# The last expert of the second pair of rows as two one-row items, in new engine orders

### What does this kernel compute?

```python
logits = xf @ Wr + br
topv, _ = lax.top_k(logits, TOPK)
thresh = topv[:, TOPK - 1:TOPK]
masked = jnp.where(logits >= thresh, logits, -jnp.inf)
weights = jax.nn.softmax(masked, axis=-1)
h = jax.nn.gelu(jnp.einsum('td,edh->eth', xf, W1) + b1[:, None, :], approximate=False)
expert_out = jnp.einsum('eth,ehd->etd', h, W2) + b2[:, None, :]
out = jnp.einsum('etd,te->td', expert_out, weights)
...
x = _layernorm(x + _L0_ffn_ref(x, ...), axis=-1)
```

### What does the change do?

Expert 7 of the second unit becomes two items, (4, 6, 7) with row 2 and (6, 8, 7) with row 3. `N_ITEMS` is 18, and what held for the last item (own banks, statistics right after each tile's `combine`, VectorE making two of four `low` parts) now holds for the last two. Each of the two has 256 token columns in `fc1`, `gelu`, `high` and `low` where the old item had 512. All four orders are new lists. Before the first `fc1`, VectorE's list no longer has `out_q:1` but one more `wlow`; ScalarE's has all eight `whigh` (fp16 parts of the weights) before or next to the first `gelu`, where five stood there; TensorE's `warm` count is 136 and was 140. Cut to its core:

```diff
--- before.py
+++ after.py
@@ -93,11 +93,13 @@
 SPLIT_FROM = 5
 
 
-ITEMS = [(0, 2, 0), (2, 4, 0)] + [(0, 4, e) for e in range(1, EXPERTS)] + [(4, 8, e) for e in range(EXPERTS)]
+ITEMS = [(0, 2, 0), (2, 4, 0)] + [(0, 4, e) for e in range(1, EXPERTS)] + [(4, 8, e) for e in range(EXPERTS - 1)] + [(4, 6, EXPERTS - 1), (6, 8, EXPERTS - 1)]
 
 BY_ROW = 2
 
 N_ITEMS = len(ITEMS)
+
+ENDING = N_ITEMS - 2
 
 COUNT0 = tuple(sum(t1 - t0 for t0, t1, _ in ITEMS[:n]) for n in range(N_ITEMS + 1))
 
@@ -147,7 +149,7 @@
 
 def lo_on_pool(n, c):
 
-    return c < 3 and n < N_ITEMS - 1 or c < 2
+    return c < 3 and n < ENDING or c < 2
 
 
 def made_by(where, n, c):
@@ -161,60 +163,63 @@
...
 ORDER = {
     "PE": """
...
-        scores:1 attend:0 warm:1 turn:1 warm:2 attend:1 warm:3 out_q:1 x2:0 warm:2 fc1:0:0 fc1:0:1 warm:1 x2:1
...
-        fc2:14:2 fc2:14:3 fc1:16:2 fc1:16:3 fc2:15:0 fc2:15:1 fc2:15:2 fc2:15:3 fc2:16:0 fc2:16:1 fc2:16:2 fc2:16:3""",
...
+        turn:0 scores:1 attend:0 warm:2 turn:1 warm:2 attend:1 warm:1 x2:0 warm:3 fc1:0:0 fc1:0:1 fc1:0:2 x2:1
+        warm:4 fc1:0:3 fc1:1:0 fc1:1:1 router:0 fc2:0:0 out_q:1 fc1:1:2 fc1:1:3 fc2:0:1 fc1:2:0 res:1 fc1:2:1
...
+        fc1:16:1 fc2:14:2 fc1:16:2 fc2:14:3 fc1:16:3 fc1:17:0 fc2:15:0 fc2:15:1 fc2:15:2 fc1:17:1 fc2:15:3 fc1:17:2
+        fc1:17:3 fc2:16:0 fc2:16:1 fc2:17:0 fc2:17:1""",
     "ACT": """
...
-        high:14:3 gelu:15:1 gelu:15:2 high:15:0 high:15:1 gelu:15:3 high:15:2 gelu:16:0 gelu:16:1 high:15:3
-        high:16:0 high:16:1 gelu:16:2 gelu:16:3 high:16:2 high:16:3""",
...
+        high:15:3 gelu:16:2 gelu:16:3 high:16:0 high:16:1 high:16:2 high:16:3 gelu:17:0 gelu:17:1 high:17:0
+        high:17:1 gelu:17:2 gelu:17:3 high:17:2 high:17:3""",
     "DVE": """
...
-        x1:0 total_w:1 down:1 out_peak:1 scores:0 x1:1 scale_w:1 wlow:0:0 turn:0 out_var:1 scores:1 ln2:0 turn:1
-        out_q:1 x2:0 ln2:1 x2_lo:0 x2:1 x2_lo:1 res:1 router:0 wlow:1:0 weigh:0 mlp_peak:1 mlp_var:1 scale_gates:0
...
-        low:15:3 combine:14 low:16:2 low:16:3 combine:15 combine:16 final_apply:1""",
...
+        scan:1 gain:1 down:0 o:1 x1:0 down:1 out_peak:1 scores:0 x1:1 wlow:0:0 wlow:1:0 turn:0 scores:1 out_var:1
+        ln2:0 turn:1 x2:0 ln2:1 x2_lo:0 x2:1 wlow:1:1 x2_lo:1 out_q:1 router:0 wlow:1:2 weigh:0 res:1 mlp_peak:1
...
+        combine:13 low:15:3 combine:14 low:16:2 low:16:3 combine:15 low:17:2 low:17:3 combine:16 combine:17
+        final_apply:1""",
...
@@ -1314,19 +1319,19 @@
                     dve.wait_ge(gates_ready, unit_of(t1 - 1) + 1)
                 gate = gate_s if is_split(n) else gate_w_all
                 for t in range(t0, t1):
-                    if n == N_ITEMS - 1:
-                        dve.wait_ge(last_done, t - t0 + 1)
+                    if n >= ENDING:
+                        dve.wait_ge(last_done, t - TILE0[1] + 1)
                     elif t == t0:
                         dve.wait_ge(fc2_done, n + 1)
                     if last_touch(n, t):
                         dve.wait_ge(combined, last_touch(n, t))
-                    bank = LAST[t - t0] if n == N_ITEMS - 1 else Y[n % YBANKS][:, t - t0, :]
+                    bank = LAST[t - TILE0[1]] if n >= ENDING else Y[n % YBANKS][:, t - t0, :]
                     v.scalar_tensor_tensor(acc[:, t, :], bank, gate[:, t, e:e + 1], acc[:, t, :], ALU.mult, ALU.add).then_inc(combined, 1)
-                    if n == N_ITEMS - 1:
-                        finish(t, t - t0)
-
-            def finish(t, j):
-                dve.wait_ge(combined, combined_by(N_ITEMS - 1, t))
+                    if n >= ENDING:
+                        finish(n, t, t - TILE0[1])
+
+            def finish(n, t, j):
+                dve.wait_ge(combined, combined_by(n, t))
                 m = step.mark(v.bn_stats(fbn[:, j, :], acc[:, t, :]))
                 dve.wait_ge(vec_step, m)
                 m = step.mark(v.bn_aggr(fmv[:, j, :], fbn[:, j, :]))
@@ -1652,10 +1657,10 @@
                         pe.wait_ge(w_lo_ready[1], e // WLOAD + 1)
                     if n == 0:
                         pe.wait_ge(wtot_moved, NORM_GROUPS)
-                    if n == N_ITEMS - 1:
+                    if n == ENDING:
                         pe.wait_ge(gwT_moved, UNITS)
                         pe.wait_ge(acc_started, UNITS)
-                    elif n >= YBANKS:
+                    elif YBANKS <= n < ENDING:
                         pe.wait_ge(combined, COUNT0[n - YBANKS + 1])
                     if not is_split(n):
                         pe.wait_ge(gelu_done, CHUNKS * (n + 1))
@@ -1663,7 +1668,7 @@
                         for c in range(CHUNKS):
                             lo_wait(pe, n, c)
                 cols = slice(j * P, (j + 1) * P)
-                bank = LAST[j] if n == N_ITEMS - 1 else Y[n % YBANKS][:, j, :]
+                bank = LAST[t0 - TILE0[1] + j] if n >= ENDING else Y[n % YBANKS][:, j, :]
                 for c in range(CHUNKS):
                     rows = slice(c * D, (c + 1) * D)
                     if not is_split(n):
```

More of the change, by code:

```diff
@@ L169 @@
[L169 to L178, removed]
@@ L179 @@
-        fc1:15:0 fc2:13:0 fc2:13:1 fc2:13:2 fc1:15:1 fc1:15:2 fc2:13:3 fc1:15:3 fc1:16:0 fc2:14:0 fc2:14:1 fc1:16:1
-        fc2:14:2 fc2:14:3 fc1:16:2 fc1:16:3 fc2:15:0 fc2:15:1 fc2:15:2 fc2:15:3 fc2:16:0 fc2:16:1 fc2:16:2 fc2:16:3""",
-    "ACT": """
[L182 to L195, removed]
-        high:14:3 gelu:15:1 gelu:15:2 high:15:0 high:15:1 gelu:15:3 high:15:2 gelu:16:0 gelu:16:1 high:15:3
-        high:16:0 high:16:1 gelu:16:2 gelu:16:3 high:16:2 high:16:3""",
@@ L198 @@
-    "DVE": """
[L199 to L202, removed]
-        x1:0 total_w:1 down:1 out_peak:1 scores:0 x1:1 scale_w:1 wlow:0:0 turn:0 out_var:1 scores:1 ln2:0 turn:1
-        out_q:1 x2:0 ln2:1 x2_lo:0 x2:1 x2_lo:1 res:1 router:0 wlow:1:0 weigh:0 mlp_peak:1 mlp_var:1 scale_gates:0
[L205 to L210, removed]
-        low:15:3 combine:14 low:16:2 low:16:3 combine:15 combine:16 final_apply:1""",
@@ new lines @@
+        warm:13 means:0 warm:8 means:1 warm:20 means:2 turn_w:0 warm:4 in_q:0 in_deq:0 warm:2 if:0 turn_w:1 warm:1
+        ctx:0 warm:4 in_q:1 g:0 ctx:1 turn_w:2 o:0 turn_small warm:5 gram:0 vw:0 vw:1 sum_w:0 warm:1 out_q:0
+        in_deq:1 res:0 warm:3 if:1 gram:1 warm:18 mlp_q:0 g:1 warm:1 gate0:0 gate1:0 warm:6 gate2:0 gate3:0 sum_w:1
+        warm:26 z_q0:0 z_q1:0 warm:2 down:0 o:1 z_q2:0 z_q3:0 warm:5 down:1 warm:1 x1:0 warm:1 scores:0 warm:4 x1:1
+        turn:0 scores:1 attend:0 warm:2 turn:1 warm:2 attend:1 warm:1 x2:0 warm:3 fc1:0:0 fc1:0:1 fc1:0:2 x2:1
@@ new lines @@
+        warm:4 fc1:0:3 fc1:1:0 fc1:1:1 router:0 fc2:0:0 out_q:1 fc1:1:2 fc1:1:3 fc2:0:1 fc1:2:0 res:1 fc1:2:1
+        fc1:2:2 turn_gates:0 fc2:1:0 fc1:2:3 bias2:0 fc2:1:1 fc1:3:0 fc1:3:1 fc2:2:0 fc1:3:2 fc1:3:3 mlp_q:1 fc2:2:1
+        gate0:1 gate1:1 fc2:2:2 fc2:2:3 fc1:4:0 gate2:1 gate3:1 fc1:4:1 fc2:3:0 fc2:3:1 fc1:4:2 fc1:4:3 fc2:3:2
+        fc1:5:0 fc2:3:3 z_q0:1 z_q1:1 z_q2:1 z_q3:1 fc2:4:0 down:2 fc1:5:1 fc1:5:2 fc2:4:1 fc1:5:3 fc1:6:0 fc2:4:2
+        fc2:4:3 x1:2 fc1:6:1 scores:2 fc1:6:2 fc1:6:3 turn:2 fc2:5:0 attend:2 fc2:5:1 fc1:7:0 fc1:7:1 fc2:5:2
@@ new lines @@
+        fc1:7:2 fc1:7:3 fc2:5:3 x2:2 fc1:8:0 fc1:8:1 fc2:6:0 fc2:6:1 router:1 fc1:8:2 fc1:8:3 fc2:6:2 fc2:6:3
+        fc1:9:0 fc1:9:1 fc2:7:0 fc1:9:2 fc1:9:3 fc2:7:1 fc2:7:2 fc1:10:0 fc2:7:3 fc1:10:1 fc1:10:2 turn_gates:1
+        fc1:10:3 fc1:11:0 fc2:8:0 fc2:8:1 fc1:11:1 fc2:8:2 fc2:8:3 fc1:11:2 fc1:11:3 fc2:9:0 fc2:9:1 fc2:9:2 bias2:1
+        fc2:9:3 fc1:12:0 fc1:12:1 fc2:10:0 fc2:10:1 fc1:12:2 fc2:10:2 fc1:12:3 fc2:10:3 fc1:13:0 fc2:11:0 fc1:13:1
+        fc2:11:1 fc1:13:2 fc2:11:2 fc1:13:3 fc2:11:3 fc1:14:0 fc1:14:1 fc2:12:0 fc2:12:1 fc2:12:2 fc1:14:2 fc2:12:3
@@ new lines @@
+        fc1:14:3 fc1:15:0 fc2:13:0 fc2:13:1 fc2:13:2 fc1:15:1 fc2:13:3 fc1:15:2 fc1:15:3 fc2:14:0 fc2:14:1 fc1:16:0
+        fc1:16:1 fc2:14:2 fc1:16:2 fc2:14:3 fc1:16:3 fc1:17:0 fc2:15:0 fc2:15:1 fc2:15:2 fc1:17:1 fc2:15:3 fc1:17:2
+        fc1:17:3 fc2:16:0 fc2:16:1 fc2:17:0 fc2:17:1""",
+    "ACT": """
+        in_u:0 round:0 round:1 in_u:1 round:2 in_q:0 turn_w:0 in_deq:0 turn_w:1 sigmoids:0 ctx:0 g:0 ctx:1 turn_w:2
+        o:0 turn_small out_var:0 out_q:0 in_deq:1 in_q:1 res:0 mlp_var:0 whigh:0:0 whigh:1:0 sigmoids:1 mlp_q:0 g:1
+        gate0:0 gate1:0 zsq0:0 gate2:0 gate3:0 zsq1:0 zsq2:0 zsq3:0 whigh:1:1 quant_z:0 z_q0:0 z_q1:0 whigh:1:2 o:1
+        z_q2:0 z_q3:0 out_var:1 x1:0 whigh:0:1 softmax:0 x1:1 turn:0 whigh:0:2 softmax:1 turn:1 gelu_table whigh:0:3
+        x2:0 x2_t:0 gelu:0:0 whigh:1:3 x2:1 gelu:0:1 gelu:0:2 x2_t:1 gelu:0:3 gelu:1:0 gelu:1:1 router:0 out_q:1
+        gelu:1:2 gelu:1:3 gelu:2:0 res:1 gelu:2:1 turn_gates:0 mlp_var:1 gelu:2:2 gelu:2:3 gelu:3:0 gelu:3:1
+        gelu:3:2 mlp_q:1 gate0:1 gate1:1 zsq0:1 gelu:3:3 gate2:1 gate3:1 gelu:4:0 zsq1:1 gelu:4:1 zsq2:1 zsq3:1
```

(33 more changed lines are left out.)

### What does the profiler show before the change?

The page is one execution under the profiler, slowest core; times in us unless marked ns, Lnnn a source line. Parts: engine busy times, 40 slices in busy tenths (PEclk is TensorE's granted clock), DMA queues, the critical chain, the costliest instruction groups (busy, mean ns, idle before and its releaser), DMA issues.

```text
span 175.6 us, 4030 instructions
## 1 busy us (share of the span) xinstructions
PE 160.7 (92%) x1425; PEld 116.3 (66%) x1425; DVE 132.9 (76%) x433; ACT 134.1 (76%) x319; POOL 71.1 (40%) x76
## 2 busy tenths in 40 slices
PE   6978898998998879999999999999999999999960
PEld 2545465955674558768787867776767677777760
DVE  0687896999999886778999968789688482443693
ACT  3659758957998788997999399766599879799800
POOL 5060222055243222050020285556475567877511
PEclk9999999999999999999999999999999999999998
DMA  4979960000000000000000000000000200000002
GB/s 90 291 238 339 333 174 2 0 4 0 0 0 4 2 0 2 4 0 0 0 0 4 2 0 4 0 0 4 0 4 4 61 5 0 0 4 0 4 0 60
DMA packets 11141, 7.17 MB, mean 41 GB/s; under 512 B 906, under 2 KB 10098, under 8 KB 11122
## 3 DMA queue, kind: packets, MB, share of 16 engines
q1 hardware_dynamic: 10162, 6.47, 12.6%
q10 hardware_dynamic: 960, 0.46, 1.0%
HBM read 6.40 MB, written 0.52 MB: 39 GB/s over the span
## 4 chain that ended last, share of the span: by engine, by line
PE 68%; DVE 16%; ACT 8%; issue 3%; DMA 3%; POOLq 0%; POOL 0%; DVEq 0%; ACTq 0%
PE Y L1670 8%; PE H L1641 8%; PE H L1646 8%; PE H L1642 8%; PE Y L1672 6%; PE Y L1674 6%; PE Y L1673 6%; ACT junk L763 3%; DMA xt<-in_x 3%; PE Y L1625 2%; PE B L1436 1%; PE A L1551 1%; DVE q_d L1070 1%; PE A L1593 1%; PE A L1538 1%
## 5 line engine op out<-in xcount | busy, mean ns | idle before, releaser
L883 ACT ACTIVATE hid<-H,b_T,w_in_scale 128x512 f32<-128x512 f32 (+1 forms) x64 | 46.9, 759 | 11.3 <-PE H L1646 9.1
L697 POOL TENSOR_TENSOR wide<-hid,h_hi 128x512 f16<-128x512 f32 x35 | 41.6, 1212 | 20.6 <-ACT h_hi L891 13.1
L1672 PE MATMUL Y<-w_hi,h_hi 128*128 128x128 f16 x176 | 30.8, 219 | 0.0
L1673 PE MATMUL Y<-w_lo,h_hi 128*128 128x128 f16 x176 | 30.8, 219 | 0.0
L1674 PE MATMUL Y<-w_hi,wide 128*128 128x128 f16 x176 | 30.8, 219 | 0.0
L1625 PE MATMUL Y<-idle 128*128 128x384 bf16 x140 | 28.2, 342 | 0.0
L1641 PE MATMUL H<-x_hi,w_hi 128*128 128x512 f16 (+1 forms) x64 | 23.9, 373 | 0.1
L1646 PE MATMUL H<-x_lo,w_hi 128*128 128x512 f16 (+1 forms) x64 | 23.8, 372 | 0.0
L1642 PE MATMUL H<-x_hi,w_lo 128*128 128x512 f16 (+1 forms) x64 | 23.8, 372 | 0.0
L1306 DVE TENSOR_TENSOR wide<-hid,h_hi 128x512 f16<-128x512 f32 x13 | 11.2, 865 | 13.0 <-ACT h_hi L891 13.0
L891 ACT ACTIVATE h_hi<-hid 128x512 f16<-128x512 f32 x32 | 18.6, 621 | 2.2 <-PE Y L1674 2.1
(11 more groups left out here) (324 smaller groups left out, 347.4 us busy)
## 6 DMA issues: line engine op xcount, KB each, us to landing
w_sb<-in_L_ffn_W SPq DMA_DIRECT2D x8, 512.0 KB, 8.2
xt<-in_x SPq DMA_DIRECT2D x2, 256.0 KB, 5.4
out<-acc SPq DMA_DIRECT2D x4, 128.0 KB, 1.8
wraw<-in_L_attn_w_gate SPq DMA_DIRECT2D x1, 320.0 KB, 5.1
ctx<-in_ctx ACTq DMA_DIRECT2D x1, 256.0 KB, 5.6
ctx<-in_ctx SPq DMA_DIRECT2D x1, 256.0 KB, 3.8
wraw<-in_L_attn_w_down SPq DMA_DIRECT2D x1, 176.0 KB, 4.7
norm_w<-in_L_attn_attn_norm_w ACTq DMA_DIRECT2D x1, 64.0 KB, 5.0
```

What stands on the lines that cost most here:

```text
L697: v.tensor_tensor(h_lo[:, n % 2, c, 0:cols], hid[:, n % 2, c, 0:cols], h_hi[:, n % 2, c, 0:cols], ALU.subtract).then_inc(h_lo_pool, 1)
L883: a.activation(hid[:, n % 2, c, 0:cols], fc1_bank(n, c)[:, 0:cols], ACT.Gelu, scale=w_in_scale[:, g, 0, l:l + 1], bias=b1_T[:, e * CHUNKS ...
L1672: t_.matmul(bank, h_hi[:, n % 2, c, cols], w_hi[1][:, e, rows], start=(c == 0), stop=False)
L1673: t_.matmul(bank, h_hi[:, n % 2, c, cols], w_lo[1][:, e, rows], start=False, stop=False)
```

### How fast was the old version?

| | busy us (share of the span) | instructions |
|---|---|---|
| TensorE matmuls | 160.7 (92%) | 1425 |
| VectorE | 132.9 (76%) | 433 |
| ScalarE | 134.1 (76%) | 319 |
| GpSimd | 71.1 (40%) | 76 |

### What happened to the run time?

Change in run time: +2.4%.

The changed kernel takes 180.71 us (median of 4, 180.4 to 181.17) where the one before takes 176.7 (median of 4 too, 176.66 to 177.38): a ratio of 1.0239, 95% interval 1.021 to 1.0269. It is slower by about 4 us, outside the range that was given. The profiled execution took 181.17 us with a span of 179.0 us, at a granted clock of 0.998 where it was 0.996 before, so the clock has no part in it.

The account below looks back on a forecast made before the run. It took TensorE as full from about 66 us and VectorE as the limit at the very end; 176.7 less 0.4 early, plus 0.4 in the tail, less 0.2 for early gaps gave 176.5 us, range 175.0 to 177.8.

Parts of the forecast that it names:

- TensorE's full stretch: From about 66 us on: TensorE full in every slice, with no gap for the moved `whigh` to close.
- two ends: Early work around the first `fc1`, 0.4 us saved, and the tail behind `fc2:15`, 0.4 us later.
- one set of transposes: Those of `out_q:1`, moved behind the first `fc1` into TensorE's later work; such a set took 0.93 us.
- The early part: Row 0's second normalisation: `out_q:1`, 1.3 us on VectorE, moves behind the first `fc1`; net 0.4 us saved.
- The assumption that the moved `whigh` fill idle time: ScalarE's moved `whigh` use its idle time; in the first 66 us they may help, an estimated 0.2 us off.
- The ending: Behind `fc2:15`: half-size ScalarE steps to the last `low`, 2.65 us, then VectorE's finishing items, 3.7 us; 0.4 us later.
- The sum: Whole kernel: 176.7 - 0.4 + 0.4 = 176.7 us, less 0.2 for gaps of the first 66 us: 176.5 us.

### Why was the prediction wrong?

The main cause of the 4 us is the new order of the work ahead of the ending, not the divided expert. With the new orders and the undivided expert the kernel took 180.23 us beside 176.19 for the one before, 0.85 us of it at the place where new and old order meet; with the divided expert and the old orders it took 177.86. In the traces TensorE needs 93.15 us before and 96.07 us after the change from the first `fc1` chunk (its third matmul) to the last chunk of item 15, with the same experts' work between.

**That TensorE's full stretch would take the new order for nothing: this failed, and it is the largest miss.** The prediction added up two ends and gave the 90 us between them no term beyond one set of transposes, since the page showed TensorE full there. A full engine stays full only as long as its order puts enough independent work under every chain that comes back to it. One such chain is the cross attention of rows 2 and 3, from the transposes of the rows that enter it to those of the rows that leave it. Before, the rows came back 13.7 us after its start and TensorE, busy with other chunks, came to them only 0.6 us later. The new list has seven `fc1` chunks between the two steps where the old one had nine, 1.3 us less of work, and the rows come back 14.2 us after the start. TensorE waits 0.3 us at the scores and 0.9 at the last transposes, and this part of the orders costs 1.4 us in the trace. In the kernel before, taking two chunks from under the attention, and nothing else, cost 1.3 us (178.01 beside 176.66 us) and brought up a wait at the same place, with a second one right behind it. Two attempts to shorten the chain in the changed kernel won nothing: a cast ahead of the normalisation on VectorE, a subtraction ahead of it on GpSimd, and the same subtraction running beside VectorE's application each held it in turn, and with both entries moved the time was 180.45 us. That lost cover costs this much at this place is shown in the kernel before; the new orders with the two chunks put back were not run.

**The early part, 0.4 us saved: wrong in sign.** The step was that VectorE's `out_q:1`, about 1.3 us between the statistics and the application of row 0's normalisation, would leave the path to the first `fc1`, and 0.9 us of transposes would join TensorE's full stretch. VectorE's timeline before reads:

```profile
61.02 0.17 DVE L1088 TENSOR_SCALAR lnv<-mv 128x2 f32<-128x2 f32 x1
...
62.68 0.60 DVE L1093 TENSOR_SCALAR xt<-u,mv,rstd 128x128 f32<-128x128 f32 x2
```

and after:

```profile
61.40 0.17 DVE L1093 TENSOR_SCALAR lnv<-mv 128x2 f32<-128x2 f32 x1
...
62.38 0.60 DVE L1098 TENSOR_SCALAR xt<-u,mv,rstd 128x128 f32<-128x128 f32 x2 [0.75 <-POOL rstd L655]
```

Half of `out_q:1` had stood in VectorE's wait for GpSimd's power, and what leaves is 1.66 less 0.98, 0.7 us. Of that little arrives, as ScalarE's timeline after shows a table load and a `whigh` ahead of row 0's fp16 rows, and another `whigh` ahead of row 1's:

```profile
61.79 1.28 ACT L903 ACT_TABLE_LOAD   x1
...
63.19 1.13 ACT L761 ACTIVATE w_hi<-w_sb,w_up 128x1024 f16<-128x1024 f32 x1
64.23 0.36 ACT L873 ACTIVATE x_hi<-H 128x256 f16<-128x256 f32 x1
...
65.90 1.14 ACT L761 ACTIVATE w_hi<-w_sb,w_up 128x1024 f16<-128x1024 f32 x1
66.94 0.37 ACT L873 ACTIVATE x_hi<-H 128x256 f16<-128x256 f32 x1
67.20 0.56 ACT L888 ACTIVATE hid<-H,b_T,w_in_scale 128x256 f32<-128x256 f32 x1
```

The assumption that the moved `whigh` fill idle time was not checked against what stands behind them. The first `fc1` comes 0.15 us earlier, less than executions differ among themselves (63.9 to 65.3 us). With these two `whigh` and one `wlow` moved to later places nothing was won either: the third matmul of the first `fc1` then waited 0.8 us for VectorE, which had the next row's statistics first, and the kernel took 181.9 us.

Behind the first `fc1` the new early part is 1.5 us longer (run with it alone: 178.09 beside 176.19 us), where 0.93 was taken. The traces show where. The transposes of `out_q:1`, which now lie here, take 0.44 us, half of the price taken. The rest, about 1.0 us, stands ahead of the fourth chunk of `fc1`:

```profile
66.61 0.81 PE L1630 MATMUL Y<-idle 128*128 128x384 bf16 x4
67.82 0.28 PE L1646 MATMUL H<-x_hi,w_hi 128*128 128x256 f16 x1 [0.40 <-ACT hid L888]
```

Four `warm` matmuls, one in the old list, and a wait fill the time until the `gelu` of the second chunk (at 67.20 above) frees the bank that this chunk needs. In ScalarE's old list this `gelu` followed directly on the first; the new one has a `whigh` and the fp16 copy of row 1 ahead of it. The wait has more than the `whigh` behind it: in the kernel without it TensorE still waited 0.3 us there. The prediction had no term for it. These parts were not run one by one.

**The ending, 0.4 us slower: right in its mechanism, 0.6 in size.** VectorE does hang behind the last `low`, and the four finishes take 3.7 us as taken. The first of them began 2.7 us after `fc2:15`'s last matmul (168.91 in the chain of waits, 171.64), where 2.65 was taken. What was predicted to end at 172.4 us ended at 175.4, as `fc2:15` was through at 168.9 and not at 166.0: the work ahead of it was late. The divided expert also adds 0.3 us outside the span, 2.1 us of time less span where kernels with one item have 1.8; the prediction had no term for it, and its cause stays open. Run alone, the divided expert cost 0.8 us in the trace and 1.1 to 2.2 us in timed runs.

**The sum** came to 176.5 us because two ends cancelled and the stretch between was taken as constant. The traces place 3.4 us in the span and 0.3 outside it; the timed runs give 3.7 to 4.8 us, so between nothing and 1.1 us stays open.

### What carries over to other kernels?

Where one engine is full and others feed it through chains, count for each chain how much independent work the order puts between its first and last step on the full engine, and set it against the chain's length in the trace; a reordering that keeps every step can take that cover away. Read the chain's length from where its last input is ready (13.7 us here), not from where the full engine takes it up (14.3 us), which may be that engine's own work. Idle time of an engine in an average is not idle time at the place where a step is moved: look at what stands behind it in that engine's list. Before one waiting entry is moved, read the other engines' lists for the same pair: GpSimd's had it too, and the first move won nothing.

### What did the runs show of the hardware?

VectorE slowed beside GpSimd. Four applications of a normalisation (128x128 f32, a tensor by two columns) took 1.12 us in the changed kernel while GpSimd was idle. They took 1.94 us in the kernel with the cast and the subtraction both moved behind the normalisation, where a GpSimd subtraction of 128x512 began 0.07 us before them (113.61 and 113.68). The Trainium skill, "SBUF — State Buffer", section "Who interferes with whom", says that `tensor_scalar` can enter a mode with two ports where its operands allow it, that GpSimd's only ports are the second pair of VectorE, and that who issues first holds them for the whole instruction, while the other is blocked. The trace agrees in direction: VectorE lost 0.8 us, and the subtraction that had begun first took its usual 1.15 us.

An engine's list is kept in order even where a later step has all it needs. In the changed kernel VectorE idled 1.45 us for a cast (110.92) and began the sums of the normalisation behind it at 111.26, 9.3 us behind the attention's first transposes; with the cast moved behind the normalisation it began them 8.0 us behind. So they could have begun near 110.0 (an estimate from these two), 0.9 us ahead of the cast. The Trainium skill, "PSUM — Partial Sum Buffer", section "Engine vs sequencer instructions", states that these queues are strictly first in, first out; these two traces agree.
